# An attention and expert block: one product moved to GpSimd, one addition turned into a DMA, weight loads spread

### What does this kernel compute?

```python
k_real = (x @ Wk).reshape(Bb, Tt, H, D)
v = (x @ Wv).reshape(Bb, Tt, H, D).astype(jnp.complex64)
k = jnp.exp(1j * (k_real * PHASE_SCALE))
rotors = jnp.exp(1j * (t[:, None, None] * freqs))[None]
out_pos = _holo_fused_step(v, rotors, jnp.conj(rotors))      # real(cumsum(v * binder) * probe) / sqrt(t + 1)
k_shifted = jnp.roll(k, 1, axis=1).at[:, 0].set(0.0)
out_assoc = _holo_fused_step(v, jnp.conj(k_shifted), k)
out = out_pos * g_pos + out_assoc * g_assoc
return out.reshape(Bb, Tt, HD) @ Wo
```

### Which lines change?

The odd associative product goes from VectorE to GpSimd, into a double buffer; ScalarE makes a second scaled copy of the odd values for it. GpSimd's addition of the two head halves becomes a second accumulating DMA, within the position heads, which are now a ring of four, and the projection reads them there. The projection follows three units after the products instead of four, and the pieces of work that go with it move one unit forward. Seven experts instead of eight are loaded early, two in each of the groups two to four and one in the fifth; nine are loaded late. The broadcast modulation input `csb` moves to another buffer.

```diff
-        LATE = 8
+        LATE = 9
-        odd_a = late[:, 4 * WIN:5 * WIN].rearrange("p (r i) -> p r i", r=2)
+        odd_a = late[:, 16 * WIN:18 * WIN].rearrange("p (s r i) -> p s r i", s=2, r=2)
-        v_odd = late[:, 5 * WIN:6 * WIN].rearrange("p (s i) -> p s i", s=2)
+        v_odd = late[:, 4 * WIN:6 * WIN].rearrange("p (k s i) -> p k s i", k=2, s=2)
...
-        parts = sb("head_parts", [P, 2, 2, WIN])
-        heads_p = sb("position_heads", [P, 2, 2, WIN])
+        heads_p = sb("position_heads", [P, 4, 2, WIN])
+        parts = heads_p[:, 2:4, :, :]
...
-        LAG = 4
-        WVT_AT = (6, 7, 8, 9)
+        LAG = 3
+        WVT_AT = (5, 6, 7, 8)
...
-                if g == 1:
-                    for e in range(E - LATE):
-                        if e == MODE:
-                            sp.wait_ge(modr_mm, 2 * B + 1)
-                            sp.wait_ge(tab_done, CB)
+                if 1 <= g <= 4:
+                    if g == 1:
+                        sp.wait_ge(modr_mm, 2 * B + 1)
+                        sp.wait_ge(tab_done, CB)
+                    for e in range(2 * g - 2, min(2 * g, E - LATE)):
                         for half, src in enumerate((egate_d, eup_d)):
                             sp.dma_start(egu_v[:, e, :, half * EH:(half + 1) * EH], ...
...
-                    wait(pe, mixed_done, u + 1)
+                    pe.wait_ge(parts_in[u % 2], 16 * (u // 2 + 1))
...
-                                            mixed[:, u % 4, q * P:(q + 1) * P], wo[:, cb, :],
+                                            heads_p[:, u % 4, 0, q * P:(q + 1) * P], wo[:, cb, :],
...
-                act.activation(v_odd[:, u % 2, :], ps[:, V + u % 2, HW:WIN], ACT.Copy,
+                wait(act, odd_a_done, u - 1)
+                act.activation(v_odd[:, 1, u % 2, :], ps[:, V + u % 2, HW:WIN], ACT.Copy, scale=gcol[:, cb, 1:2])
+                act.activation(v_odd[:, 0, u % 2, :], ps[:, V + u % 2, HW:WIN], ACT.Copy,
                                scale=gcol[:, cb, 0:1]).then_inc(vcopy_done, 1)
...
-                v.scalar_tensor_tensor(pair(EA), half(V + s, 0), gcol[:, cb, 1:2], trig[:, s, :, HW:2 * HW], ALU.mult, ALU.mult)
-                v.scalar_tensor_tensor(odd_a, half(V + s, 1), gcol[:, cb, 1:2], trig[:, s, :, 0:HW],
+                v.scalar_tensor_tensor(pair(EA), half(V + s, 0), gcol[:, cb, 1:2], trig[:, s, :, HW:2 * HW],
                                        ALU.mult, ALU.mult).then_inc(dassoc_done, 1)
...
+            def odd_assoc_products(u):
+                s = u % 2
+                pool.wait_ge(vcopy_done, u + 1)
+                pool.wait_ge(trig_done, u + 1)
+                wait(pool, sassoc_done, u - 1)
+                gp.tensor_tensor(odd_a[:, s, :, :], v_odd[:, 1, s, :].unsqueeze(1).to_broadcast([P, 2, HW]), trig[:, s, :, 0:HW],
+                                 ALU.mult).then_inc(odd_a_done, 1)
...
             def add_parts(u):
                 pool.wait_ge(kinds_in[u % 2], 16 * (u // 2 + 1))
-                wait(pool, wo_done, u - 3)
-                gp.tensor_tensor(mixed[:, u % 4, :], heads_p[:, u % 2, 0, :], heads_p[:, u % 2, 1, :], ALU.add).then_inc(mixed_done, 1)
+                gp.dma_start(heads_p[:, u % 4, 0, :], heads_p[:, u % 4, 1, :], accum_op=ALU.add).then_inc(parts_in[u % 2], 16)
```

More of the change, by code:

```diff
@@ L89, in adaln_block @@
         xn2 = late[:, 14 * WIN:16 * WIN].rearrange("p (q d) -> p q d", q=Q)
-        assert 16 * WIN <= LATE * KT * 2 * EH
-        MODE = 0
-        EARLY = 8
+        assert 18 * WIN <= LATE * KT * 2 * EH
+        EARLY = 7
         TW = WIN + 1
-        early = egu[:, MODE * KT * 2 * EH:(MODE + EARLY) * KT * 2 * EH]
-        assert MODE + EARLY == E - LATE and KT * 6 * D + KT * B * P + 7 * TW <= EARLY * KT * 2 * EH
+        early = egu[:, 0:EARLY * KT * 2 * EH]
+        assert EARLY == E - LATE == 7 and KT * 6 * D + 7 * TW <= EARLY * KT * 2 * EH
         wmod = early[:, 0:KT * 6 * D].rearrange("p (k n) -> p k n", k=KT)
-        csb = early[:, KT * 6 * D:KT * 6 * D + KT * B * P].rearrange("p (k b m) -> p k b m", k=KT, b=B)
-        ang = early[:, KT * 6 * D + KT * B * P:KT * 6 * D + KT * B * P + 7 * TW]
+        ang = early[:, KT * 6 * D:KT * 6 * D + 7 * TW]
         trow, whole = ang[:, 0:TW], ang[:, TW:3 * TW].rearrange("p (s t) -> p s t", s=2)
@@ L120, in adaln_block @@
         wvT = v_flat.rearrange("p (c e) -> p c e", c=CB)
-        parts = sb("head_parts", [P, 2, 2, WIN])
-        mixed = parts[:, :, :, :].rearrange("p a b t -> p (a b t)").rearrange("p (s t) -> p s t", s=4)
-        heads_p = sb("position_heads", [P, 2, 2, WIN])
-        hq = heads_p[:, NU % 2, :, :].rearrange("p a t -> p (a t)").rearrange("p (q d) -> p q d", q=Q)
+        heads_p = sb("position_heads", [P, 4, 2, WIN])
+        parts = heads_p[:, 2:4, :, :]
+        hq = heads_p[:, 0, :, :].rearrange("p a t -> p (a t)").rearrange("p (q d) -> p q d", q=Q)
         t_t = sb("rounded_turns", [P, WIN])
@@ L138, in adaln_block @@
         h2 = rows_flat[:, 1, :, :]
+        csb = h2.rearrange("p q d -> p (q d)").rearrange("p (k b m) -> p k b m", k=KT, b=B)
         xgT_flat = sb("xgT", [P, KT * WIN])
@@ L244, in adaln_block @@
         MOD_STEP = {0: (0, 1), 1: (2,), 2: (3,)}
-        MOD_TP = {6: 4, 7: 5, 8: 6, 9: 7, 11: 2 * B}
-        LAG = 4
-        WVT_AT = (6, 7, 8, 9)
+        MOD_TP = {5: 4, 6: 5, 7: 6, 8: 7, 10: 2 * B}
+        LAG = 3
+        WVT_AT = (5, 6, 7, 8)
         TAB_AT = {0: (4,), 1: (5,), 2: (6,), 3: (7,)}
@@ L257, in adaln_block @@
         kinds_in = [sem(f"kinds_added{n}") for n in range(2)]
+        parts_in = [sem(f"parts_added{n}") for n in range(2)]
         wk_in = [sem(f"wk_in{n}") for n in range(2)]
         wv_in = [sem(f"wv_in{n}") for n in range(2)]
-        (odd_done, vcopy_done, back_mm) = S("odd_done vcopy_done back_mm")
+        (odd_done, odd_a_done, vcopy_done, back_mm) = S("odd_done odd_a_done vcopy_done back_mm")
         (ident_done, iota_done, pc_chain, silu_done, csb_done, modc_mm, modr_mm, modc_done, modr_copied, modr_done,
@@ L268, in adaln_block @@
         (dassoc_done, sassoc_done, dpos_done, spos_done, turned, carried_sum, acar_done, fassoc_done, fpos_done,
-         added_done, mixed_done, last_mixed, wo_done) = S(
+         added_done, last_mixed, wo_done) = S(
             "dassoc_done sassoc_done dpos_done spos_done turned carried_sum acar_done fassoc_done fpos_done "
-            "added_done mixed_done last_mixed wo_done")
+            "added_done last_mixed wo_done")
         (sfix_mid, sfix_done, wvT_mm, wvT_done, fix_mm, fix_done) = S(
@@ L335, in tp_uses @@
             found = []
-            if cb in (4, 5) and g + 1 < NG:
-                found.append(("ln1", g + 1, cb - 4))
+            if cb in (3, 4) and g + 1 < NG:
+                found.append(("ln1", g + 1, cb - 3))
             if u in WVT_AT:
@@ L341, in tp_uses @@
                 found.append(("mod", MOD_TP[u]))
-            if u == CB + 2:
+            if u == CB + 1:
                 found.append(("fix",))
@@ L349, in tp_uses @@
                 found.append(("back", g - 2, cb - 1))
-            if cb == 6 and g >= 2:
+            if cb == 5 and g >= 2:
                 found.append(("router", g - 2))
@@ L628, in _ @@
                         modulation_rows(i)
-                if u == 3:
+                if u == 2:
                     pe.wait_ge(wo_in, 32)
@@ L634, in _ @@
                     project_out(u - LAG)
-            project_out(NU - 4)
             project_out(NU - 3)
@@ L1043, in read_heads @@
                 dve.wait_ge(xr_in, 16 * (g + 1))
-                if g == NG - 1:
-                    dve.wait_ge(mixed_done, NU - 1)
                 for q in range(Q):
@@ L1105, in assoc_sums @@
                 g, b, w, cb = unit(u)
+                s = u % 2
                 wait(dve, dassoc_done, u + 1)
+                dve.wait_ge(odd_a_done, u + 1)
                 for r in range(2):
-                    last = v.tensor_tensor_scan(pair(EA)[:, r, :], pair(EA)[:, r, :], odd_a[:, r, :],
+                    last = v.tensor_tensor_scan(pair(EA)[:, r, :], pair(EA)[:, r, :], odd_a[:, s, r, :],
                                                 acar[:, cb, r:r + 1] if w else 0.0, ALU.add, ALU.add)
@@ L1187, in finish_modulation @@
                 mod_chain[0] += 1
-            MOD_WORK = {3: ((GA, 0),), 4: ((GA, 1),), 5: ((GA, 2),), 6: ((GA, 3),), 10: ((CB1, 0),),
-                        11: ((GB, 0),), 12: ((GB, 1),), 13: ((GB, 2),), 14: ((GB, 3),)}
+            MOD_WORK = {3: ((GA, 0),), 4: ((GA, 1),), 5: ((GA, 2),), 6: ((GA, 3),), 9: ((CB1, 0),),
+                        10: ((GB, 0),), 11: ((GB, 1),), 12: ((GB, 2),), 13: ((GB, 3),)}
             turns(0)
@@ L1201, in _ @@
                     table_angle(m)
-                if cb == 4 and g:
+                if cb == 3 and g:
                     read_heads(g - 1)
@@ L1232, in _ @@
             dve.wait_ge(fassoc_done, NU)
```

(22 more changed lines are left out.)

### What did one profiled run look like?

One profiled execution on the slowest core, in us unless ns is written; L12 is line 12 of the kernel. 1 busy time (PEld: TensorE's weight loads), 2 busy tenths in 40 slices (PEclk: granted clock), 3 DMA queues, 4 the chain that ended last, 5 costly groups with the idle time before them and its releaser, 6 DMA issues.

```text
span 918.0 us, 11766 instructions
## 1 busy us (share of the span) xinstructions
PE 711.9 (78%) x2530; PEld 432.9 (47%) x2531; DVE 640.1 (70%) x1220; ACT 410.2 (45%) x1024; POOL 598.2 (65%) x668
## 2 busy tenths in 40 slices
PE   3786688758988889888899763138999999999900
PEld 2343355435655456554565552124665665555500
DVE  3698669969999999999999967992222222222258
ACT  3773443536845568445674411242333333333342
POOL 6675456847887878878778641245777777778610
PEclk9888999979999999999999885558999999999965
DMA  5543223854643746437464348802222222222287
GB/s 143 193 78 69 46 46 69 234 155 93 183 92 91 184 93 183 90 77 192 102 161 91 77 131 286 286 18 89 89 80 86 86 82 86 77 86 85 72 298 267
DMA packets 67613, 113.54 MB, mean 124 GB/s; under 512 B 8880, under 2 KB 46768, under 8 KB 67568
## 3 DMA queue, kind: packets, MB, share of 16 engines
q0 software_dynamic: 16656, 53.75, 26.1%
q1 hardware_dynamic: 48800, 59.27, 18.9%
q10 hardware_dynamic: 2112, 0.01, 0.1%
HBM read 48.66 MB, written 31.33 MB: 87 GB/s over the span
## 4 chain that ended last, share of the span: by engine, by line
PE 38%; DVE 19%; POOL 15%; issue 11%; DMA 10%; ACT 3%; SPq 2%; DVEq 1%; POOLq 0%; ACTq 0%
PE ps L708 16%; PE ps L724 7%; DMA position_heads<-egu 6%; POOL position_heads L1444 5%; PE ps L520 4%; POOL egu L1436 3%; PE ps L596 3%; POOL head_parts L1458 3%; PE ps L605 3%; DVE egu L1099 2%; PE ps L700 2%; PE ps L716 2%; DVE ps L1108 2%; DVE trig L1321 2%; SPq L419 2%
## 5 line engine op out<-in xcount | busy, mean ns | idle before, releaser
L596 PE MATMUL ps<-egu,attention_weights 128*128 128x512 f32 x256 | 133.5, 647 | 44.7 <-DVE turns L1059 43.4
L1444 POOL TENSOR_TENSOR position_heads<-egu,rotor_tables 128x1024 f32<-128x1024 f32 x64 | 139.6, 2181 | 43.8 <-DVE egu L1099 38.9
L520 PE MATMUL ps<-attention_weights,head_parts 128*128 128x256 f32 x512 | 134.7, 411 | 31.0 <-DVE xr_and_h L1052 25.2
L708 PE MATMUL ps<-egu,xgT 128*128 x316 | 152.5, 605 | 2.5 <-issue 1.1
L1368 DVE TENSOR_TENSOR head_parts<-head_parts,ps 128x256 f32<-128x256 f32 x79 | 33.3, 421 | 145.4 <-ACT head_parts L954 145.4
L605 PE MATMUL ps<-egu,attention_weights 128*128 128x512 f32 x256 | 128.8, 628 | 0.0
L520 PEld LDWEIGHTS ps<-attention_weights,head_parts 128*128 128x128 f32 x512 | 102.2, 208 | 51.1 <-DVE xr_and_h L1052 27.4
L1436 POOL TENSOR_TENSOR egu<-egu,rotor_tables 128x512 f32<-128x512 f32 x64 | 78.4, 1225 | 57.4 <-ACT egu L806 45.7
L1458 POOL TENSOR_TENSOR head_parts<-position_heads 128x512 f32<-128x512 f32 x63 | 96.6, 1534 | 16.5 <-DMA position_heads<-egu 16.5
L1552 POOL DMA_INDIRECT y_scratch<-xr_and_h,row_indices x79 | 78.7, 996 | 26.0 <-issue 20.8
L954 ACT ACTIVATE head_parts<-ps 128x256 f32<-128x256 f32 x79 | 30.3, 383 | 142.9 <-PE ps L708 142.9
(11 more groups left out here) (197 smaller groups left out, 1308.1 us busy)
## 6 DMA issues: line engine op xcount, KB each, us to landing
position_heads<-egu POOLq DMA_DIRECT2D x63, 512.0 KB, 4.6
y_scratch<-xgT SPq DMA_DIRECT2D x8, 1024.0 KB, 6.6
egu<-y_scratch SPq DMA_DIRECT2D x16, 512.0 KB, 7.9
xa<-in_L_attn_x_dram SPq DMA_DIRECT2D x8, 512.0 KB, 9.4
xr_and_h<-in_L_attn_x_dram SPq DMA_DIRECT2D x8, 512.0 KB, 4.4
x_scratch<-xr_and_h SPq DMA_DIRECT2D x8, 512.0 KB, 3.9
egu<-in_L_ffn_gate_w_dram SPq DMA_DIRECT2D x16, 256.0 KB, 6.5
egu<-in_L_ffn_up_w_dram SPq DMA_DIRECT2D x16, 256.0 KB, 6.9
```

Source lines behind the costliest of these rows:

```text
L520: last = nc.tensor.matmul(ps[:, WO + q // 2, (q % 2) * D:(q % 2 + 1) * D], mixed[:, u % 4, q * P:(q + 1) * P], wo[:, cb, :], start=(cb == ...
L596: last = nc.tensor.matmul(ps[:, U, :], wk[:, k, cb * P:(cb + 1) * P], hT[:, g % 2, k, :], start=(k == 0), stop=(k == KT - 1))
L708: last = nc.tensor.matmul(ps[:, 2 + (s - 1) % 2, :], xgT[:, k, (s - 1) % 4, :], egu_v[:, ds(e, 1), k, :], start=(k == 0), stop=(k == KT - 1))
L1444: gp.tensor_tensor(heads_p[:, s, :, :].rearrange("p r (par i) -> p r par i", par=2), sums_p[:, s, :, :].unsqueeze(2).to_broadcast([P, 2, 2 ...
```

### How long did it take before?

| what | before |
|---|---|
| time, median of 3 runs | 923.72 us (921.79 to 925.66) |
| profiled execution, its own time | 919.88 us |
| its span in the profile | 918.0 us |
| busy over the span: TensorE / VectorE / ScalarE / GpSimd | 711.9 / 640.1 / 410.2 / 598.2 us |
| start of the stores of x2, one for each group | 150.68, 221.37, 279.60, 337.32, 395.67, 453.81, 510.27 us |
| first and last position heads of GpSimd | 36.7 and 538.2 us |
| late expert loads start | 557.35 us |

### What happened to the run time?

The edit cost 9.7% of the run time.

| what | before | after |
|---|---|---|
| time, median of 4 runs | 923.82 us (921.79 to 925.66) | 1013.18 us (1012.21 to 1015.86) |
| ratio after to before | | 1.0974, 95% interval 1.0945 to 1.1004 |
| profiled execution, its own time; its span | 919.88; 918.0 us | 1013.19; 1011.4 us |
| busy: TensorE / VectorE / ScalarE / GpSimd | 711.9 / 640.1 / 410.2 / 598.2 us | 741.4 / 614.4 / 433.9 / 645.2 us |
| a middle group of eight units (x2 store to x2 store) | 58 us | 71 to 72 us |

The kernel became 89 us slower. The late loads, which mark the end of the attention, start 92 us later, so the whole loss lies in the attention. Three parts of the change act there: the product on GpSimd, the second accumulating DMA with lag three (the projection three units behind the products), and the loads.

A forecast was written before the change was run, and what follows sets the result against it. VectorE was taken to set the attention's pace; after the change VectorE, GpSimd and TensorE would stand level, a group taking 55.5 us. Sum: 924 - 15 (VectorE's relief) - 8 (spread loads) = 901 us, range 882 to 925.

The forecast's parts named there:

- the danger: Attention: latency; second accumulation queued behind the next unit's first, needed before the output projection, now three units after the products.
- the way from the products over projection, next values and copies back: Attention, back to VectorE: estimated at 14.5 us per two units, about the new pace; no term in the sum.
- the first accumulation's median of 4.6 us: Attention, GpSimd's DMA: the first accumulation lands in 4.6 us, taken from the profile before; the second queues behind another.
- The strongest way to the other side: Attention: second accumulation so late that TensorE stalls each unit; group 61.5 us, about 936 us; chance of slower 0.16.
- The relief of VectorE: Middle attention groups: odd product (740 ns) leaves VectorE; group 58 to 55.5 us, 15 us over some six groups.
- levelling three engines at 51 to 52 us: Middle attention group: VectorE and GpSimd at 51 us, TensorE at 52, so the group takes 55.5 us.
- The spread loads: Second attention group: sixteen loads in SyncE's queue delay the x tile, VectorE waits 8.3 us; spreading returns 8 us.

### Why was the prediction wrong?

The prediction was 901 us, with 0.75 on faster; the kernel takes 1013.18 us, 89 us more than before. The main cause is a closed circle of waits that two parts of the change make together: the second accumulating DMA, which replaced GpSimd's addition of the head halves, and the shorter lag, by which the projection follows three units after the products instead of four. The pair accounts for about 65 of the 89 us; the product's move to GpSimd, which by itself cost 24 us, makes about the rest. TensorE's projection waits for the DMA (98.0 us in all, where it waited 5.9 us for GpSimd's addition before); the values of later units come behind that projection; GpSimd's odd products wait for those values; and the next second accumulation stands behind the odd products in GpSimd's list. With lag three the circle spans two units, and one turn measured 17.1 us, against 14.5 us for two units at the old pace of 58 us in eight.

That it takes both is shown by four kernels that all have the product on GpSimd:

| | lag four | lag three |
|---|---|---|
| GpSimd adds the halves | 944.94 us | 951.64 us |
| second accumulating DMA adds them | 940.89 us | 1013.18 us |

The first of them has the loads together in the second group and the buffers of the kernel before, the others spread loads and the ring of four; it also ran on another chip. The lag costs 7 us with GpSimd's addition (4 us when each kernel is taken against the kernel before on its own chip, and the intervals overlap) and 72 us with the DMA. At lag four the DMA costs nothing that shows above the spread of the runs. So about 72 - 7 = 65 us belong to the pair.

**The step that failed.** The prediction saw the danger and gave the way from the products over projection, next values and copies back an estimate of "14.5 us per two units, about the new pace", and then left it out of the sum. By that figure a group takes 4 x 14.5 = 58 us, the pace of the kernel before, and not the 55.5 us that the sum takes. And it was too small. One turn of the way that closed took 17.1 us, and a middle group 71.5 / 4 = 17.9 us for two units; of 40 pairs of projections two units apart, in the middle groups, none started less than 14.9 us apart, and the mean was 18.1. The way had been drawn through VectorE; the one that binds goes through GpSimd's list, where both products (2.3 us) stand between the values and the next second accumulation. With the product taken back to VectorE, and the rest of the change kept, the time fell by 32.5 us to 980.65 us and TensorE's wait for the DMA from 98.0 to 55.7 us, as it would if the product lies in the circle; but the product's move alone costs 24 us, so the time does not prove it. With the two accumulations issued ahead of the odd products the kernel still took 992.78 us: GpSimd's wait for the values fell from 135.9 to 32.3 us, and GpSimd then waited 71.8 us for VectorE's heads instead. So the pair of DMA and lag is shown as the cause; how much of it the order in GpSimd's list makes is open.

The second accumulation took a median of 5.7 us to land, 5.4 us in the turn read, and nine of 63 took 10.1 to 11.4 us, issued beside SyncE's bursts of transfers. The prediction went by the first accumulation's median of 4.6 us, though that one had also taken up to 9.5 us in the kernel before. At lag four landings as long (up to 11.7 us) left TensorE waiting only 27.0 us. And after an idle stretch of 4.3 us TensorE's projection took 3.6 us at a granted clock of 0.50, the 1.2 GHz level, where it took 1.7 us at 1.00, the 2.4 GHz level, without idle time before it; so a late DMA can lengthen the turn that follows it. It need not: after 3.2 us of idle time the next but one ran at 1.00.

On the accumulating DMA the Trainium skill, page "DMA: Bandwidth & Descriptors", section "Anatomy of one DMA — SWDGE (gpsimd) path", gives a fit of 2.0 us plus the bytes over 436 GB/s; an estimate by it would be 2.6 us for 256 KB. This case doesn't agree: the least landing of the second accumulation was 3.3 us and the median 5.7.

**The strongest way to the other side** was named rightly, a late second accumulation and a stall of TensorE in each unit, but priced at 61.5 us a group and 936 us. The groups took 71 to 72 us.

**The relief of VectorE.** The prediction took 15 us of gain from it, by levelling three engines at 51 to 52 us and taking 55.5 us for a group. The busy times came out close: 52 to 54 us for VectorE, 52 for GpSimd, 55 for TensorE. The group did not follow. With the product moved alone, and GpSimd still adding the halves, the kernel took 944.94 us, 24 us more than the kernel before on that chip (921.03 us): GpSimd was then the fullest engine, 55 of 62 us in a group, and in the unit read VectorE stood idle 2.58 us until GpSimd's product was done. GpSimd's list of 6.70 us in that unit makes 53.6 us of the group; what holds the rest was not isolated. With the second DMA, lag four and spread loads GpSimd had less to do (52 us a group instead of 55), but the time was still 940.89 us; there 33 us of GpSimd's waiting for the projection, in the ring of four, and 27 us of TensorE's waiting for the DMA stand in the list of waits. Which of them holds the 16 us that this kernel lost was not isolated.

The Trainium skill, page "GPSIMD Engine Reference", section "4.1 Engine selection", advises elementwise work with two inputs to stay on VectorE, with GpSimd about twice as slow. The trace agrees in direction: 740 ns on VectorE, about 1180 ns on GpSimd where nothing overlapped it.

**The spread loads.** The prediction took 8 us. In the kernel before, with nothing changed but the spreading, VectorE's wait for the x tile shrank from 8.3 us to 2.0 at most, the second group fell from 70.7 to 61.4 us as foreseen, and the time was 926.84 us against 924.80, ratio 1.0018 (0.9998 to 1.0038). The following groups took 60 to 62 us instead of 58 and gave it back.

### What carries over to other kernels?

When engines hand work round in a ring, add up one full turn before moving anything: every wait, every instruction that stands ahead of the awaited one in an in-order list, every landing of a DMA (the longest beside its median), and divide by the number of units that the lag spans. Replacing a 1.5 us addition by a DMA of 5.7 us is free while the lag covers it, and a reduction of the lag is nearly free while the turn is short; here each alone cost 7 us or nothing and both together 68. And work moved from the fullest engine to the next one gains only what the receiver can take: here it made the receiver the fullest engine and the kernel 24 us slower.

### What did the runs show of the hardware that was not expected?

The smaller of two accumulating DMAs, issued 0.6 us behind the larger one on the same queue, landed later after its issue (256 KB: 5.7 us; 512 KB: 4.7 us, medians). Beside SyncE's bursts of transfers it took up to 11.4 us. That it waits for the larger one in the queue fits the medians and was not tested alone. GpSimd's rows overlap and overstate: the position heads show a mean of 2754 ns after the change, but where the row before them had ended first they took 2.2 us as before; the rest is overlap with the row of the DMA issue ahead (that row, 1.18 us from 494.89 us, ends 0.6 us after the heads' row begins at 495.46).
